# Laying out query spreads and high/low stacks by DMA instead of by TensorE in a fused attention and mixture-of-experts layer

## The chip, the cores and the metric

The kernel runs on the 8 cores of one Trainium2 chip. Each core works on 4 of the 32 sequences on its own, and nothing passes between the cores. The time is the device time of the slowest core in microseconds (us).

## The reference, cut to what matters

Per sequence: 256 rows of 128 features, 16 heads of 8 features, relative positions clipped at 64.

```python
x = x + attn(layernorm(x));  x = x + ffn(layernorm(x))
# attn
q, k, v = split(x @ W_qkv + b_qkv);  q = q / sqrt(8)
score = q . k  +  q . rel_emb_k[clip(j - i, -64, 64) + 64]
attn  = softmax(score)
ctx   = attn . v  +  attn . rel_emb_v[clip(j - i, -64, 64) + 64]
out   = ctx @ W_out + b_out
# ffn: 8 experts, the two best of a gate weigh in
out = sum_e w_e * ((silu(x @ w0_e) * (x @ w1_e)) @ wo_e)
```

## The kernel before, in words

The attention of a core is cut into 8 units: unit u is sequence b = u // 2 and one half of its heads (8 heads, in two groups of 4, called g2 = 0 and 1). A unit has 8 slots; a slot is 32 query rows of all 8 heads. So there are 64 slots, and every engine's program is one loop over slots, written out by hand. A place inside a slot is a half slot (two per slot). From slot 28 on the expert layer of the sequences that are done is laid between the attention work, one half of an expert per slot (`HALVES`), and after slot 63 the rest of it follows alone.

What a slot does: TensorE makes the logits (`scores`, two matmuls at L513 for q.k and 16 at L522 for the relative keys); VectorE takes the row maxima (L961); ScalarE takes the exponentials (L808); SyncE (SP) stores the probabilities to DRAM (`store_p`, L299, one DMA per slot); after every second slot SP reads the band around the diagonal back in rows shifted by one (`load_prel`, L309, four DMAs, after the store of the odd slot has landed). TensorE transposes the probabilities one slot later and the band five slots later (`band_transposes`, L547), and `context` follows every four slots. Thus the DMAs for slots n and n+1 stand in SP's program at slot n+2, and TensorE wants them at slot n+5. SP runs its instructions strictly in order, and issues all 192 DMAs of this loop.

What the matmuls of `scores` need for a unit: `qk`, in which each head's 8 features of q and k are stacked as high and low parts of a split fp32 number (stack: four parts of 32 rows each); `a2`, made from the query stack by GpSimd (`build_a2`, L361); and `a1`, the queries of each head laid into a block-diagonal pattern of 8 places (spread). Before the change TensorE lays both out with selection matrices: `stack(b, g)` is 4 matmuls (L465, L466), copied from the bank `lx_b` by ScalarE (`take_stack`, L748), and `spread(u, k)` is 4 matmuls (L481, L482), copied and masked by VectorE (`take_spread`, L905). There are 4 stacks and 4 spreads per sequence. Of the 32 in all, the 4 of unit 0 use other banks and run ahead of slot 0; the other 28 (14 stacks, 14 spreads) run in the loop, where the tables `PRE` and `FIRST` put them: 4 of them in the slots 0 to 5 (sequence 0), 8 in the slots 11 to 21 (sequence 1), 8 in the slots 25 to 37 (sequence 2), 8 in the slots 41 to 53 (sequence 3). One bank, `lx_b`, serves all these small steps in turn (`lx_free`).

`scores` of the first slot of a unit waits for the whole unit's `qk`, `a1` and `a2`, and everything behind it on TensorE waits with it, as an engine's program runs in order.

Of the kernel before, what the change touches and what calls it, by code (L numbers as in the profile page):

```python
# [23 lines left out]
P = 128  # L24
# [23 lines left out]
PRE = {"SUMS": -38, "NORM": -34, "ROWS_T": -30, "PROJECT": -26, "HI": -24, "LO": -22, "STACK0": -14, "VALUES": -13,  # L48
       "STACK1": -8, "SPREAD0": -6, "SPREAD1": -4, "STACK2": -2, "STACK3": 0, "SPREAD2": 8, "SPREAD3": 10}
FIRST = {("SUMS", 1): 1, ("NORM", 1): 6, ("ROWS_T", 1): 14, ("PROJECT", 1): 16, ("HI", 1): 18, ("LO", 1): 20,  # L50
         ("VALUES", 1): 19, ("STACK0", 1): 22, ("VALUES", 0): 2, ("STACK2", 0): 0, ("STACK3", 0): 4}
POST = {"CX0": -6, "CX1": 2, "CN_T": 4, "OUT_PROJ": 6, "NORM_2": 9, "XS": 10, "GATE": 12, "GE": 14, "GATE_SUM": 15, "WEIGHTS": 16}
FAR_T, FAR_P = 6, 12
# [35 lines left out]
def layer_program(nc, x, w_qkv, small, sel_in, ek_win, pick_in, w0, w1, wo, out):  # L89
    ctx = ExitStack()  # L90
    with ctx:
# [19 lines left out]
        sel8 = sb("sel8", [P, UB, GH, NG, 8, HD], F32R)  # L111
        oct16, oct8 = sb("oct16", [P, 16]), sb("oct8", [P, 8])
        head4 = sb("head4", [P, GH])
# [22 lines left out]
        a1 = sb("a1", [P, 2, S // 8, 8, GH])  # L136
        val = sb("val", [P, 2, NC, H, VS])
# [51 lines left out]

        pscr = nc.dram_tensor("pscr", [UH, NG, P, PW], F32, kind="Internal").ap()  # L190
# [21 lines left out]
        s_oct, s_masks, s_selr, s_sel8 = sem("s_oct"), sem("s_masks"), sem("s_selr"), sem("s_sel8")  # L212
# [7 lines left out]
        s_stk = [sem(f"s_stk{g}") for g in range(4)]  # L220
        s_sp_ps, s_a1, s_a2 = sem("s_sp_ps"), sem("s_a1"), sem("s_a2")
        s_a2f = [sem(f"s_a2f{i}") for i in range(NG)]
# [17 lines left out]
        def repeated(half, g2):  # L240

            heads = ident[:, R * half + GH * HD * g2:R * half + GH * HD * g2 + GH * HD]
            return heads.rearrange("p (h d) -> p h d", d=HD).unsqueeze(2).to_broadcast([P, GH, 8, HD])

# [3 lines left out]
        def after(stage_, b):  # L248
# [12 lines left out]
        BUILD_A2 = {(before(f"STACK{g}", b) // 2 + 1, g % 2): (UB * b + g // 2, g % 2)  # L261
# [7 lines left out]
        def _(sp):  # L269
# [41 lines left out]

            for slot in range(SLOTS + 1):
# [12 lines left out]
        def _(gp_):  # L325
# [27 lines left out]
            def build_a2(u, g2):  # L353
                b, half = divmod(u, UB)
                g = 2 * half + g2
                gp_.wait_ge(s_stk[g], b + 1)
                if u >= 2:
                    gp_.wait_ge(s_s, UH * (u - 1))
                for k in range(4):
# [3 lines left out]
                                      head4[:, :].unsqueeze(1).to_broadcast([P, R, GH]), ALU.mult).then_inc(s_a2, 1)  # L363
# [31 lines left out]
            for g2 in range(NG):  # L395
                gp_.tensor_copy(sel8[:, 1, :, g2, :, :], repeated(1, g2)).then_inc(s_sel8, 1)
# [36 lines left out]
        def _(pe):  # L433
# [26 lines left out]
            def stack(b, g, o=LX):  # L460
                pe.wait_ge(s_hi, b + 1)
                pe.wait_ge(s_lo, b + 1)
                rows = slice(32 * g, 32 * g + 32)
                for w in range(2):
                    mm(o[:, S * w:S * w + S], sel[rows, 2 * w, :], qk_hi[rows, b % 2, w, :], start=True, stop=False)  # L465
                    last = mm(o[:, S * w:S * w + S], sel[rows, 2 * w + 1, :], qk_lo[rows, b % 2, w, :],  # L466
                              start=False, stop=True)
                last.then_inc(s_stk_ps, 1)
                if o is LX:
                    lx_taken.append((s_stk[g], b + 1))  # L470

            def spread(u, k, o=LX):

                b, half = divmod(u, UB)
                pe.wait_ge(s_hi, b + 1)
                pe.wait_ge(s_lo, b + 1)
                if u == 1:
                    pe.wait_ge(s_sel8, NG)
                for i in range(2):
                    w = sel8[:, half, 2 * k + i, :, :, :].rearrange("p x q d -> p (x q d)")  # L480
                    mm(o[:, S * i:S * i + S], w, qk_hi[:, b % 2, 0, :], start=True, stop=False)  # L481
                    last = mm(o[:, S * i:S * i + S], w, qk_lo[:, b % 2, 0, :], start=False, stop=True)  # L482
                last.then_inc(s_sp_ps, 1)
                if o is LX:
                    lx_taken.append((s_a1, 2 * u + k + 1))
# [8 lines left out]
            def scores(slot):  # L494
# [133 lines left out]
            stack(0, 0, PT)  # L628
            stack(0, 1, RT)
            spread(0, 0, OB)  # L630
            spread(0, 1, HP[:, 0, :])

            def st_pre(hs):
# [5 lines left out]
                if hs in STACK:  # L639
                    lx_free()  # L640
                    stack(*STACK[hs])
# [3 lines left out]
                if hs in SPREAD:  # L645
                    lx_free()
                    spread(*SPREAD[hs])
# [80 lines left out]
        def _(act):  # L728
# [8 lines left out]
            def hi_parts(b):  # L737
                act.wait_ge(s_qk32, b * 2 + 2)
                if b >= 2:
                    act.wait_ge(s_stk_ps, (b - 1) * 4)  # L740
                    act.wait_ge(s_sp_ps, (b - 1) * UB * 2)
                f(qk_hi[:, b % 2, :, :], qk32[:, :, :], ACT.Copy).then_inc(s_hi, 1)

            def take_stack(b, g):
                act.wait_ge(s_stk_ps, b * 4 + g + 1)
                if b >= 2:
                    act.wait_ge(s_s, UB * UH * (b - 1))
                f(qk[:, b % 2, g, :, :], LX[:, :].rearrange("p (w s) -> p w s", w=2), ACT.Copy).then_inc(s_stk[g], 1)  # L748
# [5 lines left out]
            f(qk[:, 0, 0, 1, :], PT[:, S:2 * S], ACT.Copy).then_inc(s_stk[0], 1)  # L754
# [3 lines left out]
            def st_pre(hs):  # L758
# [4 lines left out]
                if hs in STACK:  # L763
                    take_stack(*STACK[hs])
# [93 lines left out]
        def _(dve):  # L858
# [41 lines left out]
            def take_spread(u, k, o=LX):  # L900

                dve.wait_ge(s_sp_ps, 2 * u + k + 1)
                if u >= 2:
                    dve.wait_ge(s_s, UH * (u - 1))
                V.tensor_tensor(a1[:, u % 2, :, :, 2 * k:2 * k + 2].rearrange("p o q i -> p i o q"),  # L905
# [34 lines left out]
            for g2 in range(NG):  # L940
                V.tensor_copy(sel8[:, 0, :, g2, :, :], repeated(0, g2)).then_inc(s_selr, 1)
# [8 lines left out]
            take_spread(0, 0, OB)  # L950
# [3 lines left out]
            take_spread(0, 1, HP[:, 0, :])  # L954
            V.tensor_copy(qk[:, 0, 1, 1, :], RT[:, S:2 * S]).then_inc(s_stk[1], 1)  # L955
# [116 lines left out]
            def chain(hs):  # L1072
# [17 lines left out]
                if hs in SPREAD:  # L1090
# [105 lines left out]
```

## Time and profile before

| | |
|---|---|
| time, median of 3 runs | 272.17 us (272.17 to 272.42) |
| the profiled execution | 272.51 us, of which the span of its slowest core is 270.7 us |
| spans of the 8 cores | 268.0 to 270.7 us |
| busy, of the span | TensorE 92%, its weight loads 77%, VectorE 65%, ScalarE 53%, GpSimd 33% |
| DMA engines | 40% busy, 23.4 MB moved |

Busy time of TensorE is time in which a matmul was under way; shares are averages over stages with different limits, so the stretches and the waits say more than the table. The page cuts the span into 40 slices (one is 6.8 us). Times of rows are microseconds from the start of the span, on the slowest core. "SPq" is the queue of SyncE; its rows are the instructions that issue DMAs, not the transfers.

### The profile page before, as it was taken

What the parts mean: (1) busy time and instruction counts of PE and PEld (TensorE: products, weight loads), DVE (VectorE), ACT (ScalarE), POOL (GpSimd) and SP (SyncE); (2) the same over time, 40 slices, a digit from 0 to 9 for tenths busy, and PEclk for the clock granted to TensorE, in tenths of its full rate; (3) what the DMA queues carried; (4) which work ended last, traced back from release to release, by engine and by line L of the source; (5) the groups of instructions that cost most, each with busy time, mean ns of one, the idle gap of its engine ahead of it and who ended that gap; (6) DMA issues with size and microseconds to landing.
All of it is one profiled execution on the core that took longest, in us unless ns stands there. A gap on an engine that the chain in (4) does not pass through costs nothing.

```text
span 270.7 us, 8901 instructions; the slowest of 8 cores (268.0 to 270.7 us)
## 1 busy us (share of the span) xinstructions
PE 247.8 (92%) x3470; PEld 209.1 (77%) x3470; DVE 176.2 (65%) x422; ACT 142.3 (53%) x321; POOL 89.0 (33%) x159
## 2 busy tenths in 40 slices
PE   6759979998898898999999999999999999888993
PEld 2337657786677687888998898888988889877993
DVE  4977754575576679447674686365657555379883
ACT  1135654746456475756575757575757572322220
POOL 4506999698022344702123154311111210010000
PEclk9765888999999999999999999999999999999999
DMA  6993543543455454434353444444444442000000
GB/s 120 268 281 107 114 102 74 116 118 71 101 107 118 87 105 80 75 71 91 63 91 59 88 91 96 75 90 90 73 76 88 92 92 41 2 0 4 19 2 19
DMA packets 42473, 23.40 MB, mean 86 GB/s; under 512 B 8512, under 2 KB 41664, under 8 KB 42432
## 3 DMA queue, kind: packets, MB, share of 16 engines
q1 hardware_dynamic: 42432, 22.84, 39.8%
q8 instruction: 28, 0.46, 0.8%
q14 instruction: 13, 0.11, 0.3%
HBM read 13.19 MB, written 9.63 MB: 84 GB/s over the span
## 4 chain that ended last, share of the span: by engine, by line
PE 68%; DMA 11%; DVE 10%; SPq 4%; issue 4%; ACT 2%; DVEq 0%; ACTq 0%
PE o_b L612 11%; PE pt_b L534 7%; PE s_b L522 6%; DMA pscr<-prob 6%; PE h_b L598 5%; PE rt_b L571 5%; PE s_b L513 4%; DMA prel<-pscr 4%; PE h_b L600 4%; PE h_b L599 4%; PE rt_b L547 4%; SPq L309 4%; PE rt_b L574 2%; DVE nmax L961 2%; PE lx_b L465 2%
## 5 line engine op out<-in xcount | busy, mean ns | idle before, releaser
L961 DVE TENSOR_REDUCE nmax<-s_b 128x2 f32<-128x512 f32 x50 | 34.5, 689 | 41.7 <-PE s_b L522 41.6
L808 ACT ACTIVATE prob<-s_b,nmax 128x256 f32<-128x256 f32 x100 | 42.0, 471 | 35.5 <-DVE nmax L961 35.5
L375 POOL TENSOR_TENSOR pm<-pT,tri 128x256 f32<-128x256 f32 x32 | 23.4, 732 | 91.6 <-ACT pT L816 89.7
L816 ACT ACTIVATE pT<-pt_b 128x512 f32<-128x512 f32 x64 | 38.3, 599 | 12.6 <-PE pt_b L534 11.2
L534 PE MATMUL pt_b<-small_sb,prob 128*128 128x128 f32 x256 | 39.8, 280 | 0.0
L612 PE MATMUL o_b<-wo_sb,ffn 128*128 128x128 f32 x256 | 34.2, 276 | 3.5 <-DVE resid L1053 3.4
L361 POOL TENSOR_TENSOR a<-qk,head 128x256 fp32r<-128x256 f32 x56 | 32.6, 614 | 10.1 <-ACT qk L748 10.1
L612 PEld LDWEIGHTS o_b<-wo_sb,ffn 128*128 128x128 f32 x256 | 31.2, 191 | 4.5 <-DVE ffn L1042 3.7
L598 PE MATMUL h_b<-xw_hi,w_hi 128*128 128x256 f32 x100 | 31.8, 318 | 0.0
L534 PEld LDWEIGHTS pt_b<-small_sb,prob 128*128 128x128 f32 x256 | 31.1, 146 | 0.4 <-issue 0.2
L547 PE MATMUL rt_b<-small_sb,prel 128*128 128x128 f32 x128 | 25.2, 279 | 4.2 <-DMA prel<-pscr 3.5
L824 ACT ACTIVATE rT<-rt_b 128x256 f32<-128x256 f32 x41 | 15.7, 384 | 25.2 <-PE rt_b L547 25.2
L513 PE MATMUL s_b<-qk,a 128*128 128x256 f32 x100 | 24.8, 330 | 3.8 <-DVE qk L955 3.4
L600 PE MATMUL h_b<-xw_hi,w_lo 128*128 128x256 f32 x100 | 28.2, 282 | 0.0
L599 PE MATMUL h_b<-xw_lo,w_hi 128*128 128x256 f32 x100 | 28.0, 280 | 0.0
L522 PE MATMUL s_b<-ek,a 64*32 64x72 f32 (+15 forms) x800 | 23.3, 291 | 0.0
L571 PE MATMUL rt_b<-pT,val 128*32 128x128 f32 x512 | 20.4, 275 | 1.8 <-issue 1.0
L839 ACT ACTIVATE ffn<-h_b 128x512 f32<-128x512 f32 x25 | 15.0, 601 | 11.2 <-PE h_b L600 11.2
L547 PEld LDWEIGHTS rt_b<-small_sb,prel 128*128 128x128 f32 x128 | 15.4, 142 | 6.7 <-issue 5.6
L598 PEld LDWEIGHTS h_b<-xw_hi,w_hi 128*128 128x128 f32 x100 | 18.8, 188 | 2.2 <-issue 0.7
L1036 DVE SCALAR_TENSOR_TENSOR ffn<-ffn,h_b 128x512 f32<-128x512 f32 x25 | 17.0, 681 | 5.2 <-ACT ffn L839 5.2
L1053 DVE SCALAR_TENSOR_TENSOR resid<-o_b,wf,resid 128x128 f32<-128x128 f32 x64 | 19.3, 343 | 1.3 <-PE o_b L612 1.3
(157 smaller groups left out, 489.6 us busy)
## 6 DMA issues: line engine op xcount, KB each, us to landing
prel<-pscr SPq DMA_DIRECT2D x128, 64.0 KB, 2.9
pscr<-prob SPq DMA_DIRECT2D x32, 160.0 KB, 3.0
pscr<-prob SPq DMA_DIRECT2D x16, 128.0 KB, 3.1
pscr<-prob SPq DMA_DIRECT2D x16, 96.0 KB, 3.1
prob<-w SPq DMA_DIRECT2D x1, 1024.0 KB, 11.1
ffn<-w SPq DMA_DIRECT2D x1, 1024.0 KB, 13.5
resid<-x SPq DMA_DIRECT2D x4, 128.0 KB, 5.9
out<-resid SPq DMA_DIRECT2D x4, 128.0 KB, 2.5
```

What stands on the lines that cost most here:

```text
L513: mm(o[:, g2, 0:S], a2[:, u % 2, g2, QS * n:QS * n + QS, :].rearrange("p q h -> p (q h)"), qk[:, b % 2, 2 * half + g2, 1, :], start=True, ...
L522: last = mm(o[32 * i:32 * i + 32, g2, k0:k0 + width], a1[rows, u % 2, oct_, :, :].rearrange("p q h -> p (q h)"), ek[rows, c, j0:j0 + width ...
L534: last = tr(PT[:, S * g2 + P * kc:S * g2 + P * kc + P], prob[:, v % 2, n, g2, P * kc:P * kc + P], ident)
L547: last = tr(RT[:, P * g2:P * g2 + P], prel[:, n, g2, :], ident)
L571: mm(o_of(g2, m), val[:, b % 2, kc, UH * half + GH * g2 + m, :], pT[:, k, :, g2, kc, m, :], start=(kc == 0), stop=False)
L598: mm(o_m, w01_hi[:, i, e, cols], xw_hi[:, b % 2, :], start=True, stop=False)
L599: mm(o_m, w01_hi[:, i, e, cols], xw_lo[:, b % 2, :], start=False, stop=False)
L600: last = mm(o_m, w01_lo[:, i, e, cols], xw_hi[:, b % 2, :], start=False, stop=True)
L612: last = mm(OB[:, D * c:D * c + D], act_of[j % RING][:, S * m + P * c:S * m + P * c + P], wo_sb[:, e, m, :], start=(m == 0), stop=(m == NM ...
L808: f(prob[:, u % 2, n, g2, :], logits(slot)[:, g2, 0:S], ACT.Exp, bias=nmax[:, slot % 2, g2:g2 + 1], scale=1.0).then_inc(s_exp, 1)
L816: f(pT[:, hu % 2, hp, :, :, :, :].rearrange("p x c h q -> p (x c) h q"), PT[:, :].rearrange("p (a q h) -> p a h q", a=NG * NC, h=GH), ACT. ...
L961: V.tensor_reduce(nmax[:, slot % 2, :], logits(slot)[:, :, 0:S], AX.X, ALU.max, negate=True).then_inc(s_mx, 1)
```

## The change

The stacks and spreads of unit 0 stay as they are. For all other units they become DMAs, all issued by SP inside its loop:

- A stack becomes 6 DMAs inside SBUF (`stack` in SP's program), rows of 1 or 2 KB per partition. The 14 stacks are issued by SP at slots 0, 1 (sequence 0), 11 to 14 (sequence 1), 23, 24, 26, 27 (sequence 2) and 39, 40, 42, 43 (sequence 3): 84 DMAs.
- For the spreads TensorE transposes the queries of each sequence back to rows (`query_rows`, 2 transposes), ScalarE copies them with the heads innermost (`take_queries`), SP stores them to DRAM (`store_queries`, 4 DMAs in all, at slots 1, 10, 21 and 37), and SP reads them from there into the pattern of `a1` in runs of 16 bytes (`load_queries`). A unit takes 16 such loads, each into 8 partitions with 32 runs per partition. They are issued four per slot, in the fourth to seventh slot of the unit before (3 to 6 for unit 1, 11 to 14 for unit 2, 19 to 22 for unit 3, and so on): 112 DMAs for the 7 units.
- In a slot of SP's program the order is: store of the slot's probabilities (waits for its exponentials), band loads, stack, query store, query loads.
- `scores` of units 1 to 7 waits for the landing of these DMAs.
- GpSimd clears one half of `a1` once at the start instead of making half of a selection matrix; VectorE makes one small mask more (`head_part`).

```diff
-PRE = {... "STACK0": -14, "VALUES": -13,
-       "STACK1": -8, "SPREAD0": -6, "SPREAD1": -4, "STACK2": -2, "STACK3": 0, "SPREAD2": 8, "SPREAD3": 10}
-FIRST = {... ("VALUES", 1): 19, ("STACK0", 1): 22, ("VALUES", 0): 2, ("STACK2", 0): 0, ("STACK3", 0): 4}
+PRE = {... "STACK0": -18, "VALUES": -13,
+       "STACK1": -16, "STACK2": -12, "STACK3": -10, "QROWS": -24}
+FIRST = {("QROWS", 0): 1, ("QROWS", 1): 18, ...
+         ("VALUES", 1): 19, ("STACK0", 1): 22, ("STACK1", 1): 24, ("STACK2", 1): 26, ("STACK3", 1): 28, ("VALUES", 0): 2, ("STACK2", 0): 0, ("STACK3", 0): 2}
+A1_SLOT = 3
+A2_AT = {0: (None, None, 3, 4), 1: (-3, -2, 0, 1), 2: (-6, -3, 0, 1), 3: (-6, -3, 0, 1)}
...
+        qd = nc.dram_tensor("qd", [2, S, D], F32, kind="Internal").ap()
+        def scr_queries(u, g2, place):
+            b, half = divmod(u, UB)
+            return bass.AP(qd.tensor, (b % 2) * S * D + place * D + (NG * half + g2) * GH * HD,
+                           [[GH, HD], [8 * D, S // 8], [1, GH]])
...
-        STACK = {before(f"STACK{g}", b): (b, g) for b in range(NB) for g in range(4) if b > 0 or g > 1}
-        SPREAD = {before(f"SPREAD{k}", b): (UB * b + k // 2, k % 2) for b in range(NB) for k in range(4)
-                  if b > 0 or k > 1}
+        STACK = {before(f"STACK{g}", b) // 2: (b, g) for b in range(NB) for g in range(4) if b > 0 or g > 1}
+        QROWS = {before("QROWS", b): b for b in range(NB)}
...
+            def store_queries(b):
+                sp.wait_ge(s_qr, b + 1)
...
+                sp.dma_start(qd[b % 2].rearrange("(c p) d -> p c d", p=P),
+                             qrow[:, :].rearrange("p (c d) -> p c d", c=NC)).then_inc(s_qst, 16)
+
+            def load_queries(u, g2, places):
+                if u >= 2:
+                    sp.wait_ge(s_s, UH * (u - 1))
+                sp.wait_ge(s_qst, 16 * (u // UB + 1))
+                sp.wait_ge(s_a1z, 1)
+                for q in places:
+                    rows = slice(R * g2 + HD * q, R * g2 + HD * q + HD)
+                    sp.dma_start(a1[rows, u % 2, :, q, :], scr_queries(u, g2, q)).then_inc(s_a1d[u % 2], 16)
+
+            def stack(b, g):
+                sp.wait_ge(s_hi, b + 1)
+                sp.wait_ge(s_lo, b + 1)
+                if b >= 2:
+                    sp.wait_ge(s_s, UB * UH * (b - 1))
+                rows, k = slice(32 * g, 32 * g + 32), b % 2
+                sp.dma_start(qk[0:32, k, g, :, :].bitcast(F32), qk_hi[rows, k, :, :].bitcast(F32)).then_inc(s_stk[g], 16)
...
+                sp.dma_start(qk[96:128, k, g, :, :].bitcast(F32), qk_lo[rows, k, :, :].bitcast(F32)).then_inc(s_stk[g], 16)
+
             for slot in range(SLOTS + 1):
                 if slot < UH * NU:
                     store_p(slot)
                 t = slot - 1
                 if 0 <= t < UH * NU and t % 2 == 1:
                     load_prel(t // UH, t % UH - 1)
+                if slot in STACK:
+                    stack(*STACK[slot])
+                for hs in (2 * slot - 2, 2 * slot - 1):
+                    if hs in QROWS:
+                        store_queries(QROWS[hs])
+                u, k = slot // UH + 1, slot % UH - A1_SLOT
+                if u < NU and 0 <= k < 4:
+                    load_queries(u, k // 2, range(4 * (k % 2), 4 * (k % 2) + 4))
...
+            gp_.memset(a1[:, 1, :, :, :], 0.0).then_inc(s_a1z, 1)
...
+            def query_rows(b):
+                pe.wait_ge(s_qk32, b * 2 + 2)
+                for c in range(NC):
+                    last = tr(LX[:, D * c:D * c + D], qk32[:, 0, P * c:P * c + P], ident)
+                last.then_inc(s_qr_ps, 1)
+                lx_taken.append((s_qr, b + 1))
...
                 if n == 0:
-                    pe.wait_ge(s_stk[2 * half], b + 1)
-                    pe.wait_ge(s_stk[2 * half + 1], b + 1)
-                    pe.wait_ge(s_a1, 2 * (u + 1))
+                    if u == 0:
+                        pe.wait_ge(s_stk_boot, 2)
+                    else:
+                        pe.wait_ge(s_stk[2 * half], stacked(b, 2 * half))
+                        pe.wait_ge(s_stk[2 * half + 1], stacked(b, 2 * half + 1))
+                    if u == 0:
+                        pe.wait_ge(s_a1, 2)
+                    else:
+                        pe.wait_ge(s_a1d[u % 2], 256 * ((u + 1) // 2))
...
+            def take_queries(b):
+                act.wait_ge(s_qr_ps, b + 1)
+                if b >= 1:
+                    act.wait_ge(s_qst, 16 * b)
+                f(qrow[:, :].rearrange("p (y d h) -> p y h d", d=HD, h=GH),
+                  LX[:, 0:NC * D].rearrange("p (y h d) -> p y h d", d=HD, h=GH), ACT.Copy).then_inc(s_qr, 1)
```

## Rows read from the trace of the kernel before

**Rows 1.** The page, TensorE's busy tenths and granted clock in 40 slices.
```profile
PE   6759979998898898999999999999999999888993
PEclk9765888999999999999999999999999999999999
```
**Rows 2.** Busy time by stretch (from:to, length, engines, clock, DMA share, GB/s).
```profile
18.00:29.00 11.00, 11.00 (x96) 7.91 (x97) 7.19 (x21) 4.47 (x10) 6.25 (x12) 0.50 0.51 151
39.20:42.60 3.40, 3.40 (x26) 2.47 (x25) 1.29 (x3) 1.44 (x3) 3.32 (x6) 0.50 0.47 87
118.00:224.00 106.00, 105.39 (x1619) 92.95 (x1616) 67.60 (x162) 68.33 (x160) 22.83 (x36) 1.00 0.42 82
```
**Rows 3.** Waits of TensorE over the span (who, for whom, us, times, longest).
```profile
PE rt_b L547 <- DMA prel<-pscr: 3.5, 4, 2.0
...
PE s_b L513 <- DVE qk L955: 3.4, 1, 3.4
```
**Rows 4.** Groups by line: the work removed (busy, mean ns, idle before).
```profile
L905 DVE TENSOR_TENSOR a<-lx_b,oct 128x512 f32<-128x512 f32 x14 | 15.4, 1100 | 2.4 <-PE lx_b L482 2.3
...
L748 ACT ACTIVATE qk<-lx_b 128x512 fp32r<-128x512 f32 x14 | 8.4, 597 | 1.4 <-PE lx_b L466 1.4
```
**Rows 5.** TensorE's instructions in order: one removed stack, and what follows it.
```profile
167.39 0.38 PE L465 MATMUL lx_b<-qk_hi,sel 32*128 32x256 f32 x1
...
168.05 0.39 PE L598 MATMUL h_b<-xw_hi,w_hi 128*128 128x256 f32 x1
```
**Rows 6.** Single lines: SP's issue instructions (ns, min/median/max) and time to landing.
```profile
L309 SPq DMA_DIRECT2D prel<-pscr x128: 320/431/3404, 27.3 to 225.4; - x128
...
DMA to landing us min/median/max: 1.9/2.9/5.1
```
**Rows 7.** SP's instructions in order of time (start, us, line, count).
```profile
4.08 2.28 SPq L283 DMA_DIRECT2D pscr<-zt  x4
...
20.80 6.38 SPq L299 DMA_DIRECT2D pscr<-prob  x3
```
**Rows 8.** The same in a later stretch: one store and the four band loads behind it.
```profile
119.71 0.38 SPq L299 DMA_DIRECT2D pscr<-prob  x1
120.18 1.86 SPq L309 DMA_DIRECT2D prel<-pscr  x4
```
**Rows 9.** SP's stores of slots 11, 22, 26, 42 and 54, from narrow windows.
```profile
51.95 0.59 SPq L299 DMA_DIRECT2D pscr<-prob  x1
...
81.73 0.38 SPq L299 DMA_DIRECT2D pscr<-prob  x1
...
93.04 0.38 SPq L299 DMA_DIRECT2D pscr<-prob  x1
...
148.60 0.38 SPq L299 DMA_DIRECT2D pscr<-prob  x1
...
190.50 0.38 SPq L299 DMA_DIRECT2D pscr<-prob  x1
```
**Rows 10.** First score matmuls of units 1, 2, 3, 4, 6, 7.
```profile
38.92 0.54 PE L513 MATMUL s_b<-qk,a 128*128 128x256 f32 x2
...
60.93 0.48 PE L513 MATMUL s_b<-qk,a 128*128 128x256 f32 x2
...
83.09 0.48 PE L513 MATMUL s_b<-qk,a 128*128 128x256 f32 x2
...
109.43 0.48 PE L513 MATMUL s_b<-qk,a 128*128 128x256 f32 x2
...
166.65 0.48 PE L513 MATMUL s_b<-qk,a 128*128 128x256 f32 x2
...
193.70 0.48 PE L513 MATMUL s_b<-qk,a 128*128 128x256 f32 x2
```
**Rows 11.** DMA queue over the page, and in the window 268:270.7 (packets, MB, share).
```profile
q1 hardware_dynamic: 42432, 22.84, 39.8%
...
q1 hardware_dynamic: 272, 0.13, 16.7%
```

More of the change, by code:

```diff
@@ L219, in layer_program @@
         s_hi, s_lo, s_stk_ps, s_v_ps, s_v = (sem(n) for n in ("s_hi", "s_lo", "s_stk_ps", "s_v_ps", "s_v"))
-        s_stk = [sem(f"s_stk{g}") for g in range(4)]
+        s_stk_boot, s_stk = sem("s_stk_boot"), [sem(f"s_stk{g}") for g in range(4)]
         s_sp_ps, s_a1, s_a2 = sem("s_sp_ps"), sem("s_a1"), sem("s_a2")
+        s_qr_ps, s_qr, s_qst, s_a1z = (sem(n) for n in ("s_qr_ps", "s_qr", "s_qst", "s_a1z"))
+        s_a1d = [sem(f"s_a1d{i}") for i in range(2)]
         s_a2f = [sem(f"s_a2f{i}") for i in range(NG)]
@@ L238, in layer_program, with repeated, stacked @@
             "s_h0", "s_h1", "s_th", "s_ag", "s_ug", "s_wo", "s_acc", "s_out"))
-        def repeated(half, g2):
-            heads = ident[:, R * half + GH * HD * g2:R * half + GH * HD * g2 + GH * HD]
+        def repeated(g2):
+            heads = ident[:, GH * HD * g2:GH * HD * g2 + GH * HD]
             return heads.rearrange("p (h d) -> p h d", d=HD).unsqueeze(2).to_broadcast([P, GH, 8, HD])
+        def stacked(b, g):
+            return 96 * (b + 1) if g > 1 else 96 * b
         def before(stage_, b):
@@ L355, in build_a2 @@
                 g = 2 * half + g2
[L356 removed]
+                gp_.wait_ge(s_stk[g], stacked(b, g))
+                gp_.wait_ge(s_head, 1)
                 if u >= 2:
@@ L458, in project, with stack, spread @@
                     lx_taken.append((s_qk32, b * 2 + 2))
[L460 to L462 removed]
+            def stack(g, o):
+                pe.wait_ge(s_hi, 1)
+                pe.wait_ge(s_lo, 1)
                 rows = slice(32 * g, 32 * g + 32)
                 for w in range(2):
[L465 to L466 removed]
+                    mm(o[:, S * w:S * w + S], sel[rows, 2 * w, :], qk_hi[rows, 0, w, :], start=True, stop=False)
+                    last = mm(o[:, S * w:S * w + S], sel[rows, 2 * w + 1, :], qk_lo[rows, 0, w, :],
                               start=False, stop=True)
                 last.then_inc(s_stk_ps, 1)
[L469 to L478, printed above, removed]
+            def spread(k, o):
+                pe.wait_ge(s_hi, 1)
+                pe.wait_ge(s_lo, 1)
                 for i in range(2):
[L480 to L482 removed]
+                    w = sel8[:, 2 * k + i, :, :, :].rearrange("p x q d -> p (x q d)")
+                    mm(o[:, S * i:S * i + S], w, qk_hi[:, 0, 0, :], start=True, stop=False)
+                    last = mm(o[:, S * i:S * i + S], w, qk_lo[:, 0, 0, :], start=False, stop=True)
                 last.then_inc(s_sp_ps, 1)
[L484 to L485 removed]
+            def query_rows(b):
[4 more added lines that the diff above has]
+                lx_taken.append((s_qr, b + 1))
             def values(b):
@@ L627, in _ @@
             pe.wait_ge(s_selr, NG + 1)
[L628 to L631, printed above, removed]
+            stack(0, PT)
+            stack(1, RT)
+            spread(0, OB)
+            spread(1, HP[:, 0, :])
             def st_pre(hs):
@@ L644, in st_pre @@
                     values(VALUES[hs])
-                if hs in SPREAD:
+                if hs in QROWS:
                     lx_free()
-                    spread(*SPREAD[hs])
+                    query_rows(QROWS[hs])
                 if hs == FAR_T:
```

74 lines of the change are left out of this document (38 added, 36 removed).

## The prediction

> **What bounds the kernel now.** I read the two lines of slices first, then busy time by stretch, then TensorE's waits, then SP's own rows. The slices show TensorE at 9 tenths almost throughout from slice 15 on, at full clock [rows 1]; the stretch 118 to 224 us (slots 34 to 63) has it busy 105.39 of 106.00 us [rows 2]. There TensorE is the bound, and work taken off it counts in full. Before that it is near its bound but also waits: 3.5 us for band loads, and once 3.4 us for the first unit's `qk` [rows 3]. SP, not on the page's list of engines, matters most here. One DMA costs it about 0.43 us (median 0.431) [rows 6]; from one issue to the next it is 0.47 us, a store or a band load alike: store at 119.71, first load at 120.18, four loads in 1.86 us [rows 8]. In a unit of 8 slots SP issues 8 + 16 = 24 DMAs, 11.3 us of the some 27 us that a unit takes (106 us for 30 slots is 3.5 us a slot; earlier slots are shorter). It is idle over half of the time, but only on average: the first thing to ask of this change is where its bursts lie.
>
> **What it removes.** A stack or a spread costs TensorE 4 matmuls: in the full stretch the stack at 167.39 is followed by the next work at 168.05, 0.66 us with the gap of a change of operand that would be there anyway [rows 5]; I take 0.5 us. 28 of them are 14 us; 8 transposes are added; no row of theirs is among these, but each is one matmul of a stack's four at most (0.5 / 4), so 0.9 us in all. So TensorE loses 13 us of work; 15 of the 28 steps lie in slots 28 to 53, where it is the bound: 7.3 us. VectorE loses 14 times 1.10 = 15.4 us, ScalarE 8.4 us [rows 4]; ScalarE gains 4 copies under 0.6 us. Neither is the bound, and these hide behind TensorE; if that cover went, they would be gains, not costs. `head_part` is one small reduction on VectorE ahead of slot 0: 0.3 us on the way to the first scores, no row shows it, bounds 0 and 0.6. GpSimd's memset replaces two copies and hides behind the DMAs of the start.
>
> **What it adds: 200 DMAs in SP's program,** 84 for stacks, 4 query stores, 112 query loads. No row shows such loads (16-byte runs into 8 partitions) or copies inside SBUF. SP's price for issuing one: I take 0.47 us, since 128-run band loads and 256-run stores cost the same [rows 8]. Lower bound 0.40 (a store takes 0.38 by itself [rows 8]), upper bound 0.57 (four in 2.28 us at the start [rows 7]). Below nothing is excluded, as each is an instruction that SP must execute. Landing after the end of the issue: band loads take 1.9 to 5.1 us, median 2.9, from issue [rows 6]; less the issue that is 1.5 at least and 2.5 at the median; a query load moves 4 KB, so I take 2.2, bounds 1.5 and 2.5.
>
> The new waits sit in three places. SP's queue: behind the loads stand the next store and the next band loads. TensorE: the first `scores` of units 1 to 7 waits for all 16 loads, and everything of TensorE's stands behind it; every other engine lives off those scores. And SP at slot s cannot pass the store of slot s, which waits for the exponentials of slot s. So the last four loads of a unit are issued only after the exponentials of a slot that lies two before the one that needs them.
>
> **The sum, boundary by boundary.** Need: instructions times 0.47 plus 2.2. Have: from the store that opens the burst [rows 9] to the first score matmul of the unit [rows 10].
> - Unit 1: from SP's first free moment, 20.80 [rows 7], through slot 6: 7 stores, 12 band loads, 12 stack DMAs, 1 query store, 16 loads, 48 x 0.47 = 22.6, so 43.4, landed 45.6. Needed 38.92. Late by 6.7.
> - Unit 2: sequence 1's four stacks fall on the same slots 11 to 14 as the loads: 4 + 8 + 24 + 16 = 52 issues, 24.4 + 2.2 = 26.6 us. There are 60.93 - 51.95 = 9.0. Late by 17.6, the largest term. TensorE work removed in this stretch is swallowed by the wait.
> - Unit 3: no stack nearby, so the last slot decides: store, 4 band loads, 4 loads, 9 x 0.47 + 2.2 = 6.4, against 83.09 - 81.73 = 1.4. Late by 5.1; less 1.3 for the work removed in slots 16, 20 and 21: 3.8.
> - Unit 4: slots 26 to 30 hold 5 stores, 12 band loads, 12 stack DMAs and 16 loads, 45 x 0.47 + 2.2 = 23.4, against 109.43 - 93.04 = 16.4. Late by 7.0.
> - Unit 6: the same burst in slots 42 to 46: 23.4 against 166.65 - 148.60 = 18.1. Late by 5.3.
> - Unit 7: last slot, 6.4 against 193.70 - 190.50 = 3.2; late by 3.2, less three removed steps, 1.5: 1.7. Unit 5 has the same shape: 3.2 less 1.3, 1.9.
>
> Sum: 6.7 + 17.6 + 3.8 + 7.0 + 1.9 + 5.3 + 1.7 = 44.0 us. Two small terms go with it. After TensorE had waited 3.4 us ahead of slot 0 [rows 3], its granted clock was 0.50 (the 1.2 GHz level) over 18 to 29 us, and again for 3.4 us at 39.2, behind a wait for band loads of up to 2.0 us [rows 2, 3]. Such a stretch costs half its length, 1.7 us for the short one. Seven waits of 2 to 18 us will bring some; where SP paces the next burst it costs nothing, so I take +5 (bounds 0 and 12). Against it, the 3.5 us for band loads [rows 3] mostly vanish into the new waits: -3. Net +46.
>
> The profiled execution takes 272.5 (span 270.7 and 1.8 around it), 0.3 above the median of 272.2; the forecast is 272.2 + 46 = 318.
>
> The same sum at 0.40 and 1.5 gives 2.6 + 13.3 + 2.4 + 3.1 + 0.6 + 1.5 + 0.4 = 23.9, so 296. At 0.57 and 2.5 it gives 11.8 + 23.1 + 4.9 + 11.8 + 3.1 + 10.1 + 2.9 = 67.7, with clock 6 more: 346.
>
> **Rivals.**
> 1. The queue takes it. If issuing were cheap, or hidden in SP's idle half, only TensorE's saving would be left: 7.3 us in slots 28 to 53 and some 5 of the other 6 before: 272.2 - 12 = 260. It speaks for it that SP is idle over half of a unit. It decides at the burst of slots 11 to 14: 40 new issues would have to fit in 9.0 us beside 12 old ones and the landing, (9.0 - 5.6 - 1.5) / 40 = 0.05 us each; the cheapest issue of the trace is 0.320 [rows 6]. The Trainium skill, "DMA: Bandwidth & Descriptors", section "Issuing engines are not separate DMA queues", says that the issue time on a sequencer is usually small relative to the DMA itself; for one DMA the rows agree (0.43 against 2.9 us), and by that rule the sum would be this rival's. It does not hold for 16 or 40 in a row.
> 2. The transfer of the short runs, not their issue, is the limit. A packet costs 39.8% x 16 x 270.7 us / 42432 = 41 ns on the page's mean, and 16.7% x 16 x 2.7 us / 272 = 27 ns in an undisturbed store of 512-byte runs [rows 11]. A unit's loads are 16 x 256 = 4096 runs. If all 16 DMA engines share them, 256 runs at 27 to 41 ns are 7 to 10 us per engine and fit behind SP's 16 issues nearly. If a load into 8 partitions uses only 8 engines, it is 512 runs, 13.8 us at 27 ns; beside the 0.42 that is busy already [rows 2] that is 13.8 / 0.58 = 24 us for loads whose slots last some 14, so some 10 us late at each of seven boundaries, 17.6 at unit 2: 272 + 6 x 10 + 18 = 350. No row shows a 16-byte run; that each packet moves 1/32 of the bytes speaks against it. The page named above has in its section "Why a DMA increments its semaphore by 16 and not by 1" that a DMA uses the largest number of engines up to 16 that divides the slowest dimension of both sides, here 8. No row here shows such a load, but by that rule the 8-engine case would be the one that counts.
> 3. The price per issue is right but the boundaries are softer: SP gets ahead, or TensorE makes up after a wait, since slots before 28 are partly bound by latency. That halves the terms of units 3 to 7 (20 us to 10) and those of 1 and 2 by a fifth: 272 + 46 - 15 = 303. It is inside the range.
> 4. The change does nothing that can be measured: gains and waits would have to cancel.
>
> **How the numbers follow.** Forecast with its bounds 0.64, rival 2 0.14, rival 3 0.14, rival 1 0.05, rival 4 0.01, anything else slower 0.02. The range 292 to 348 leaves out rival 1, 4 and nearly all of rival 2. Slower by over 0.2% (about what a measurement of this kernel can tell from no change): 0.94; faster 0.05; same 0.01.
>
> **What would show it.** In the changed profile: SP issuing without a pause from slot 11 to slot 14, 52 DMAs in about 24 us; TensorE's largest wait at L513's counterpart for the landing of `a1`, about 7, 18, 4, 7, 2, 5 and 2 us at the seven boundaries; DMA share above 0.43 but below 0.8; slots between boundaries a little shorter than before; stretches of half clock behind the longest waits. Were SP's issues near 0.1 us, or `a1` landed before its unit, the forecast is wrong from the first term; were SP idle while TensorE waits for `a1`, it is rival 2.

## The result, and the profile after

The changed kernel takes 359.85 us (median of 4 runs, 357.76 to 360.24) against 272.3 us of the kernel before beside it: 1.319 times as long, 95% interval 1.314 to 1.325. It is slower, as forecast, but by 87.6 us and not by 46: outside the range of 292 to 348.

The page of the changed kernel (core 3, span 358.3 us): busy tenths of TensorE, its granted clock and the DMA engines in 40 slices of 9.0 us.

```profile
PE   6483609930079529951699699933998799998895
...
PEclk9659676975559958995599969995899899999998
DMA  6963542332322533334224433243244232400000
```

The row of nines of [rows 1] is gone: TensorE stands nearly still in slices 6, 10, 11 and 19, and its clock falls to half behind many of these holes. The DMA engines' busy share is lower than before (34.6% of the span against 39.8%). TensorE's waits (who, for whom, us in total, times, longest):

```profile
PE s_b L576 <- issue: 41.5, 6, 9.3
PE rt_b L610 <- DMA prel<-pscr: 21.7, 5, 7.3
PE s_b L576 <- DMA a<-qd: 19.7, 1, 19.7
```

L576 is the first score matmul, L513 before; "issue" is here the same wait for the query loads, six times, for which the trace names no releaser. In [rows 3] there was no such wait, and band loads cost 3.5 us. Each wait over 1 us of the two kinds, in order of time (the bracket is the idle time before the matmul):

```profile
38.27 0.48 PE L610 MATMUL rt_b<-small_sb,prel 128*128 128x128 f32 x1 [7.26 <-DMA prel<-pscr]
...
53.40 0.77 PE L576 MATMUL s_b<-qk,a 128*128 128x256 f32 x2 [9.04 <-issue]
...
79.48 0.66 PE L610 MATMUL rt_b<-small_sb,prel 128*128 128x128 f32 x2 [5.68 <-DMA prel<-pscr]
...
100.70 0.55 PE L576 MATMUL s_b<-qk,a 128*128 128x256 f32 x1 [19.70 <-DMA a<-qd]
...
132.49 0.77 PE L576 MATMUL s_b<-qk,a 128*128 128x256 f32 x2 [9.35 <-issue]
...
163.41 0.66 PE L610 MATMUL rt_b<-small_sb,prel 128*128 128x128 f32 x2 [5.87 <-DMA prel<-pscr]
...
173.01 0.77 PE L576 MATMUL s_b<-qk,a 128*128 128x256 f32 x2 [8.09 <-issue]
...
206.34 0.55 PE L576 MATMUL s_b<-qk,a 128*128 128x256 f32 x1 [3.07 <-issue]
...
237.84 0.41 PE L610 MATMUL rt_b<-small_sb,prel 128*128 128x128 f32 x2 [2.00 <-DMA prel<-pscr]
...
247.32 0.55 PE L576 MATMUL s_b<-qk,a 128*128 128x256 f32 x1 [8.63 <-issue]
...
279.66 0.47 PE L576 MATMUL s_b<-qk,a 128*128 128x256 f32 x2 [3.33 <-issue]
```

The seven L576 rows are the seven unit boundaries, 61.2 us in all, and unit 2's is the largest, as the forecast has it. The four L610 rows, 20.8 us of the 21.7, are in no term of it. Now SP's own instructions in slots 11 to 14, the burst ahead of unit 2 (L315 store, L325 band loads, L354 to L359 stack copies, L345 query loads):

```profile
68.27 0.41 SPq L315 DMA_DIRECT2D pscr<-prob  x1
68.78 0.52 SPq L354 DMA_DIRECT2D qk<-qk_hi  x1
69.35 0.57 SPq L355 DMA_DIRECT2D qk<-qk_hi  x1
69.97 1.18 SPq L356 DMA_DIRECT2D qk<-qk_lo  x1
...
73.11 2.15 SPq L345 DMA_DIRECT2D a<-qd  x4
75.36 0.42 SPq L315 DMA_DIRECT2D pscr<-prob  x1
75.88 1.84 SPq L325 DMA_DIRECT2D prel<-pscr  x4
77.81 0.52 SPq L354 DMA_DIRECT2D qk<-qk_hi  x1
...
96.43 2.15 SPq L345 DMA_DIRECT2D a<-qd  x4
98.69 0.41 SPq L315 DMA_DIRECT2D pscr<-prob  x1
```

There is no pause: 52 issues from 68.27 to 98.58, 30.3 us, and 2.1 us later, at 100.70, TensorE starts. A band load is as before 0.47 us from the next, a query load 0.55, a stack copy 0.62. SP is the bound here; the question is how much of the 88 us each part owes.

A natural experiment lies in the cores. Single line L345 on core 2 and on core 3 (ns, min/median/max):

```profile
L345 SPq DMA_DIRECT2D a<-qd x112: 265/361/499, 36.1 to 265.2; - x112
...
L345 SPq DMA_DIRECT2D a<-qd x112: 265/486/1458, 35.8 to 277.1; - x112
```

Every even-numbered core issues a query load in 361 ns, every odd one in 486 (medians). Band loads cost both the same (426 and 424 ns on these two), stores 381 and 413 ns. 112 x 0.125 = 14.0 us of SP's time, and 64 x 0.03 = 2 us; the spans of the even cores are 343.7 to 346.3 us, of the odd ones 355.6 to 358.3, some 12 us apart. In the kernel before, and with the stacks alone (below), there is no such order. The same program with 0.1 us more per query load is slower by most of it.

### The profile page after: what moved, and what is told of

It reads as the page before. It is cut to its first block, busy times and chain, and to the rows that moved or that the text cites. A ratio compares the mean times of both kernels' runs of the same rounds, so it can differ in the third digit from the quotient of the medians.

```text
span 358.3 us, 8880 instructions; the slowest of 8 cores (343.7 to 358.3 us)
## 1 busy us (share of the span) xinstructions
PE 252.2 (70%) x3366; PEld 209.4 (58%) x3366; DVE 162.7 (45%) x409; ACT 137.7 (38%) x311; POOL 88.6 (25%) x158
## 3 DMA queue, kind: packets, MB, share of 16 engines
q1 hardware_dynamic: 77120, 27.50, 34.6%
## 4 chain that ended last, share of the span: by engine, by line
PE 52%; SPq 17%; issue 16%; DVE 7%; DMA 5%; ACT 2%; POOL 0%; DVEq 0%; ACTq 0%; POOLq 0%
PE o_b L675 8%; PE pt_b L597 6%; PE s_b L585 5%; PE s_b L576 5%; PE rt_b L634 4%; PE rt_b L610 4%; PE h_b L661 4%; SPq L325 4%; DMA prel<-pscr 3%; PE h_b L663 3%; PE h_b L662 3%; SPq L345 3%; SPq L355 2%; DVE nmax L1028 2%; PE rt_b L637 2%
## 5 line engine op out<-in xcount | busy, mean ns | idle before, releaser
L1028 DVE TENSOR_REDUCE nmax<-s_b 128x2 f32<-128x512 f32 x50 | 34.6, 691 | 133.0 <-PE s_b L585 133.0
L576 PE MATMUL s_b<-qk,a 128*128 128x256 f32 x100 | 28.1, 367 | 65.6 <-issue 41.5
L576 PEld LDWEIGHTS s_b<-qk,a 128*128 128x128 f32 x100 | 17.9, 224 | 69.9 <-issue 63.0
L597 PE MATMUL pt_b<-small_sb,prob 128*128 128x128 f32 x256 | 43.8, 299 | 1.6 <-ACT pT L880 1.4
L610 PE MATMUL rt_b<-small_sb,prel 128*128 128x128 f32 x128 | 27.8, 302 | 24.2 <-DMA prel<-pscr 21.7
L419 POOL TENSOR_TENSOR a<-qk,head_part 128x256 fp32r<-128x256 f32 x56 | 32.5, 614 | 17.6 <-DMA qk<-qk_lo 17.6
L597 PEld LDWEIGHTS pt_b<-small_sb,prob 128*128 128x128 f32 x256 | 34.1, 156 | 3.1 <-issue 1.5
L661 PE MATMUL h_b<-xw_hi,w_hi 128*128 128x256 f32 x100 | 33.6, 336 | 0.9 <-DVE ffn L1103 0.7
L610 PEld LDWEIGHTS rt_b<-small_sb,prel 128*128 128x128 f32 x128 | 16.6, 153 | 27.7 <-issue 19.4
L662 PE MATMUL h_b<-xw_lo,w_hi 128*128 128x256 f32 x100 | 29.1, 291 | 0.0
L585 PE MATMUL s_b<-ek,a 64*32 64x72 f32 (+15 forms) x800 | 25.3, 314 | 0.0
L634 PE MATMUL rt_b<-pT,val 128*32 128x128 f32 x512 | 22.6, 300 | 1.5 <-issue 1.5
L662 PEld LDWEIGHTS h_b<-xw_lo,w_hi 128*128 128x128 f32 x100 | 20.0, 200 | 0.0
```

What stands on the lines that cost most here:

```text
L576: mm(o[:, g2, 0:S], a2[:, u % 2, g2, QS * n:QS * n + QS, :].rearrange("p q h -> p (q h)"), qk[:, b % 2, 2 * half + g2, 1, :], start=True, ...
L585: last = mm(o[32 * i:32 * i + 32, g2, k0:k0 + width], a1[rows, u % 2, oct_, :, :].rearrange("p q h -> p (q h)"), ek[rows, c, j0:j0 + width ...
L597: last = tr(PT[:, S * g2 + P * kc:S * g2 + P * kc + P], prob[:, v % 2, n, g2, P * kc:P * kc + P], ident)
L610: last = tr(RT[:, P * g2:P * g2 + P], prel[:, n, g2, :], ident)
L634: mm(o_of(g2, m), val[:, b % 2, kc, UH * half + GH * g2 + m, :], pT[:, k, :, g2, kc, m, :], start=(kc == 0), stop=False)
L661: mm(o_m, w01_hi[:, i, e, cols], xw_hi[:, b % 2, :], start=True, stop=False)
```

## The experiments

Theory A: the time that SP needs to issue the DMAs is what costs. Theory B: the transfers. Others come as they are named. Times of runs of one call stand beside the same kernel before, 270.97 us in the first, 271.02 in the second, 271.9 and 271.2 in the last two.

**Query loads alone.** The stacks go back to TensorE, SP loses their 84 copies:

```diff
-                if slot in STACK:
-                    stack(*STACK[slot])
```

> Query loads by DMA as in the changed kernel, stacks back on TensorE as before; nothing of the computation is left out. Theory A (SP's issue time is the bound, with the prices of the changed kernel's trace: 0.55 us from one query load to the next): the burst of slots 11 to 14 shrinks from 52 to 28 issues, the wait ahead of unit 2 falls from 19.7 to about 10 us, units 4 and 6 to about 4 us, while units 3, 5 and 7 keep theirs; 302 to 322 us. Theory B (the 16-byte transfers are what is slow): the boundaries stay as late as they are, 345 to 360 us. Theory C (the copies inside SBUF are the whole harm): back to 265 to 275 us.

Measured: 330.2 us, ratio 1.220 (1.214 to 1.225), above A's 302 to 322. TensorE's wait for the loads is 42.1 us, for band loads 7.0:

```profile
PE s_b L559 <- issue: 42.1, 7, 9.3
PE rt_b L593 <- DMA prel<-pscr: 7.0, 4, 3.1
```

Unit 2's wait fell from 19.7 to 8.2 us, while unit 3's stayed at 9.35. So A has the waits nearly as they came and the total too low. C falls, and B's 345 to 360 is missed by 15 us; this run does not show yet that what is left is not the transfers.

**Stacks alone.** The spreads go back to TensorE, SP loses the query stores and loads:

```diff
-                u, k = slot // UH + 1, slot % UH - A1_SLOT
-                if u < NU and 0 <= k < 4:
-                    load_queries(u, k // 2, range(4 * (k % 2), 4 * (k % 2) + 4))
```

> Stacks by DMA as in the changed kernel, spreads back on TensorE and VectorE as before. Nothing of the computation is left out. Theory A: there is no wait for a landing right behind its issue (the copies have 2 or more slots of slack), so what is left is that the band loads are issued late behind 12 or 24 copies at 0.62 us each: waits for band loads of 10 to 16 us in all, less 7 us of TensorE work removed, 276 to 286 us. Theory B: no short runs, so nothing is lost and TensorE's saving shows, 264 to 269 us. Theory C: 340 us or more.

Measured: 299.6 us, 28.6 above the kernel before (1.106). All three expectations missed it. The two parts add up: 59.3 and 28.6 are 87.9, the whole change's 87.6. What the stacks cost TensorE is mostly a wait for band loads, 29.1 us in nine places. The copies themselves are waited for once, by way of GpSimd, which makes `a2` from them (3.5 us, at unit 2):

```profile
PE s_b L536 <- POOL a L383: 3.5, 1, 3.5
```

How the band loads come late is seen in SP's rows behind slot 14 (L304 store, L314 band loads), and in TensorE's row that waited:

```profile
77.49 1.06 SPq L304 DMA_DIRECT2D pscr<-prob  x2
81.41 1.74 SPq L314 DMA_DIRECT2D prel<-pscr  x4
```

```profile
85.65 0.66 PE L570 MATMUL rt_b<-small_sb,prel 128*128 128x128 f32 x2 [5.28 <-DMA prel<-pscr]
```

The late store of slot 15 goes out with that of slot 16 in 77.49 to 78.55. Then SP, late as it is, idles for 2.9 us, as the band loads must wait for the landing of slot 15's store; they are out at 83.15 and TensorE goes on at 85.65. A late store is followed by two landings in a row, its own and that of the band loads.

**Long runs.** The same 112 loads in the same places, but one run per partition; the pattern of `a1` is left unmade:

```diff
-                    sp.dma_start(a1[rows, u % 2, :, q, :], scr_queries(u, g2, q))
+                    sp.dma_start(a1[rows, u % 2, 4 * q:4 * q + 4, :, :].rearrange("p o q h -> p (o q h)"),
+                                 qd[(u // UB) % 2, HD * q:HD * q + HD, :])
```

> The changed kernel with the same 112 query loads at the same places of SP's program, but each moves one run of 512 bytes into each of its 8 partitions instead of 32 runs of 16 bytes: same bytes, same count of DMAs, 8 packets in place of 256. The pattern of a1 is then not the right one. Theory A: the time stays within 3% of the changed kernel's 360 us, the issues still take 0.45 to 0.55 us each; if fewer runs make an issue cheaper it shows in the issue times and the time falls by that alone. Theory B: it falls to 300 us or below.

Measured: 345.7 us, ratio 1.277 (1.257 to 1.297), 14 us or 4% below the changed kernel where A had at most 3%, and far from B's 300. The issue got cheaper (core 2, then core 3), by 66 ns on both, 7.4 us for 112:

```profile
L345 SPq DMA_DIRECT2D a<-qd x112: 261/295/1868, 32.9 to 251.2; - x112
...
L345 SPq DMA_DIRECT2D a<-qd x112: 263/420/2090, 35.6 to 262.7; - x112
```

Ahead of unit 2 the last of its loads ends at 95.30 and the score starts at 96.86, 1.6 us behind it, in place of 2.1:

```profile
93.39 1.91 SPq L345 DMA_DIRECT2D a<-qd  x4
```

```profile
96.86 0.77 PE L576 MATMUL s_b<-qk,a 128*128 128x256 f32 x2 [18.43 <-DMA a<-qd]
```

Half a microsecond at each of seven boundaries is 3.5 us more. So short runs have a price, about 11 of the 14 us by these two, most of it in the issue; the wait of 18.43 us stays.

**Warm clock.** Dummy matmuls fill TensorE's waits for the loads:

```diff
+                if n == 0 and u > 0:
+                    pe.wait_ge(s_exp, NG * (before_on_logits(slot) + 1))
+                    for _ in range(WARM[u]):
+                        mm(o[:, 0, :], zeros[:, 0:P], zeros[:, :], start=True, stop=True)
```

> The changed kernel with dummy matmuls on TensorE (32, 80, 36, 32, 12, 32 and 13 of 512 bf16 columns, for units 1 to 7) ahead of the wait for the query loads, into the bank that the first scores of the unit then overwrite. They take about as long as the wait, so they fill it and move nothing else. Theory D (some 20 us of the 88 us are TensorE at half clock behind its waits, which adds to what SP costs): half-clock time falls well below 100 us, and the time to 335 to 350 us. Theory A alone (SP paces, the clock is hidden behind it): 357 to 364 us.

Measured: 349.9 us, ratio 1.293 (1.264 to 1.321), at the edge of D's range. The clock's slices:

```profile
PEclk9999699967999999987999999989999999999999
```

The mean granted clock of the slowest core rose from 0.835 to 0.958 of full speed, and the time fell by 10 us, by the ratios by 0.027 or 7 us; the intervals overlap, so half clock costs somewhere between nothing and 16 us, with 7 to 10 the likeliest. At least some 71 of the 88 us are not the clock.

**Query loads on ScalarE's queue,** stacks on TensorE:

```diff
-                    sp.dma_start(a1[rows, u % 2, :, q, :], scr_queries(u, g2, q))
+                    act.dma_start(a1[rows, u % 2, :, q, :], scr_queries(u, g2, q))
```

> As the run with the query loads alone (stacks on TensorE), but ScalarE issues the 112 query loads, two behind its exponentials and two at the end of each of the same slots; SP keeps only the four query stores. The transfers are the same. Theory A (the queue that issues them is the cause): SP's queue is as free as before, so the waits for band loads vanish, and what is left is that the last two loads of a unit are issued at the end of the slot two before their use: 266 to 288 us, from 330. Theory B (the landing or the short runs are the cause, whichever engine issues): 315 us or more.

Measured: 292.9 us, ratio 1.079 (1.073 to 1.085), from 330.2: 37 us gone with the transfers unchanged, which is not B. But 22 are left, 5 above A's upper end. The waits for the loads are 8.9 us in place of 42.1 (8.3 on core 3), and a new one stands under them, for ScalarE's copy of a stack, late because ScalarE has the loads to issue as well:

```profile
PE s_b L546 <- issue: 8.9, 5, 2.8
PE lx_b L493 <- ACT qk L781: 4.5, 1, 4.5
```

**Stacks spread evenly.** The 84 copies on SP, 3 to 5 per slot instead of 6:

```diff
-                if slot in STACK:
-                    stack(*STACK[slot])
+                for part in PARTS.get(slot, []):
+                    stack_part(*part)
```

> As the run with the stacks alone by DMA, with the same 84 copies issued by SP, but spread over more slots: 3 per slot in ten slots ahead of sequences 2 and 3, 5 per slot in slots 11 to 15 for sequence 1, 4 per slot in slots 0 to 2. Theory A-burst (what costs is a burst that makes the store of an odd slot late, and with it the band load that must wait for that store's landing): the shifts at sequences 2 and 3 (8 and 4 us) vanish, 278 to 291 us. Theory A-total (the number of issues counts, wherever they lie): 296 to 303 us.

Measured: 287.05 us, ratio 1.058 (1.053 to 1.064), within A-burst's 278 to 291: from the first score of slot 24 to the end it loses 2.1 us against the kernel before where the six-fold bursts lost 12.5. What is left arises mostly ahead of slot 24, where 24 copies still fall on 5 slots; 5.8 us of it are one wait at unit 2 for the `a2` that GpSimd makes from the copies.

**Dummy issues.** The kernel before, with 8 tiny DMAs to an unused place where a stack's copies would be:

```diff
+                if slot in BURST:
+                    for i in range(8):
+                        rows = slice(32 * (i % 4), 32 * (i % 4) + 32)
+                        sp.dma_start(spare[BURST[slot] + i], zt[rows, 0:16]).then_inc(s_spare, 16)
```

> The kernel before, nothing moved, with 8 tiny DMAs (32 rows of 64 bytes to an unused place of DRAM) issued by SP at each of the 14 places where the changed kernel issues the 6 copies of a stack: about the same time of SP's (8 x 0.47 = 3.8 us against 6 x 0.62 = 3.7). Theory A (the issue alone does the harm): the run with the stacks alone, 299.6 us, plus the TensorE work that is not saved here, 299 to 308 us. Theory B (the copies' traffic, or waits for their landing, does it): 271 to 278 us.

Measured: 296.9 us, ratio 1.095 (1.086 to 1.104), 25.8 us for DMAs that move 2 KB each and that no engine but SP knows of (SP waits for them once, at the end). A's 299 to 308 is missed by 2, B's 271 to 278 by 19. SP's rows in slots 13 and 14:

```profile
65.99 3.72 SPq L325 DMA_DIRECT2D spare<-zt  x8
69.81 0.38 SPq L303 DMA_DIRECT2D pscr<-prob  x1
70.28 1.85 SPq L313 DMA_DIRECT2D prel<-pscr  x4
72.18 3.68 SPq L325 DMA_DIRECT2D spare<-zt  x8
```

Nor do the transfers land later: a band load lands 2.4 us after its issue (median), 2.9 in the kernel before and 2.2 in the changed one. This shows A for the stacks: the issue alone, at 0.47 us, does nearly all of the harm.

**Query loads on ScalarE, stacks on SP** (both edits above together).

> The changed kernel with the query loads issued by ScalarE as in the run above and the stacks by SP. Theory A: the two parts add, so the time is that of the stacks alone, 300 us, give or take what the loads on ScalarE cost beside (0 to 12 us): 294 to 312 us. Theory B: 335 us or more.

Measured: 304.8 us, ratio 1.124 (1.113 to 1.134), in A's range. Only the engine that issues the loads was changed (with it, their place inside the slot), and 54 of the 88 us are gone.

**Query loads on SP, 8 per slot in two slots** in place of 4 per slot in four:

```diff
-                if u < NU and 0 <= k < 4:
-                    load_queries(u, k // 2, range(4 * (k % 2), 4 * (k % 2) + 4))
+                if u < NU and 0 <= k < 2:
+                    load_queries(u, k, range(8))
```

> As the run with the query loads alone on SP (330 us), with the 16 loads of a unit issued 8 per slot in the fourth and fifth slot of the unit before, instead of 4 per slot in the fourth to seventh: the same count, landed two slots earlier. Theory A1 (the loads hurt mainly because the last four are issued behind the exponentials of the slot two before their use, so they land 3 us or more too late at every unit): TensorE's wait for the loads falls from 42 to below 15 us; the longer burst gives some of it back as waits for band loads; 298 to 315 us. Theory A2 (the count of issues per unit is what matters): 325 to 335 us.

Measured: 299.8 us, ratio 1.106 (1.098 to 1.113), from 330.2 with as many issues: half of the loads' harm was where they stood.

```profile
PE rt_b L593 <- DMA prel<-pscr: 12.3, 4, 5.4
PE s_b L559 <- issue: 12.2, 5, 3.6
```

The wait for the loads fell by 30 us, that for band loads rose by 5. Both are as A1 has them.

**Late only.** The kernel before, with the spreads of units 4 to 7 by DMA from ScalarE, three loads per slot in the first six slots of the unit before:

```diff
+                u_, k_ = slot // UH + 1, slot % UH
+                if 4 <= u_ < NU and 3 * k_ < 16:
+                    load_queries(u_, range(3 * k_, min(16, 3 * k_ + 3)))
```

> The kernel before, with only the spreads of units 4 to 7 (slots 29 to 53) by DMA: ScalarE issues their loads, three per slot at the end of the first six slots of the unit before. Theory A (what costs is lateness, in slots where the queue or the landing cannot keep up; the saving of TensorE is real): 8 spreads of 0.5 us are saved, 2 x 2 transposes added, and nothing waits: 3 to 4 us below the kernel before, 0.985 to 0.99 of it. Rival E (TensorE's saving does not show, as ScalarE's issue time of 8 us per unit delays the exponentials): 1.00 to 1.02 of it.

Measured: 271.3 us, ratio 0.999 (0.9965 to 1.002): the same time. A's 0.985 to 0.99 is missed; Rival E's 1.00 to 1.02 starts inside the interval.

**Late, both parts.** As before, and the stacks of sequences 2 and 3 on SP, two copies per slot:

```diff
+                    PARTS.setdefault(UB * UH * b - 10 + n // 2, []).append(part)
...
+                for part in PARTS.get(slot, []):
+                    stack_part(*part)
```

> As the run above, and the stacks of sequences 2 and 3 by DMA too, issued by SP two per slot over twelve slots, so that SP is busy some 2.6 us of a slot of 3.5 us. Theory A: another 8 x 0.5 us of TensorE saved, so 6 to 8 us below the kernel before, 0.972 to 0.98 of it. Rival F (even two copies per slot make a band load late now and then): 0.99 to 1.01.

Measured: 269.9 us, ratio 0.994 (0.991 to 0.998): faster than both kernels, by a quarter of what A has for it, and in Rival F's range.

**Late, copies where SP has no band loads:**

```diff
-                    PARTS.setdefault(UB * UH * b - 10 + n // 2, []).append(part)
+                    PARTS.setdefault(UB * UH * b - 9 + 2 * (n // 4), []).append(part)
```

> As the run with the spreads of units 4 to 7 and the stacks of sequences 2 and 3 by DMA (0.994 of the kernel before), but the copies are issued four at a time in the slots in which SP has no band loads, instead of two in every slot; same copies, same TensorE program. There TensorE still waited 6.9 us for band loads, since the copies stood between a store and the loads that wait for its landing. Theory A (the chain store, landing, band load is what a queue must not make late): the waits for band loads fall to 2 to 4 us and the time to 0.98 to 0.99 of the kernel before. Rival G (the waits come from the fuller queue or from traffic as such): 0.99 to 1.00.

Measured: 269.3 us, ratio 0.993 (0.990 to 0.996); the wait for band loads is 4.9 us in place of 6.9. A's 2 to 4 us and 0.98 to 0.99 are missed, and the time is in Rival G's range; it doesn't tell itself apart from the run above. It is the fastest kernel of the study by its median, 1.9 us below the one before.

## Why the prediction was right or wrong

The bound, SP's issue time, was right; one of the paths by which it costs was left out, and the size with it: slower by 87.6 us where 46 was forecast. By its own steps:

- **SP without a pause from slot 11 to 14, its bursts the bound:** right, and shown three ways: dummy issues alone cost 25.8 us, another queue for the same transfers takes 37 us back, and the cores with dearer issues are the slower ones.
- **0.47 us per issue for everything:** wrong for the copies inside SBUF (0.62, above the upper bound of 0.57) and somewhat for the query loads (0.55 in a burst on the slowest core; 0.50 later). Single issues of 1.1 to 2.1 us come on top. The burst ahead of unit 2 took 30.3 us, not 24.4; the one ahead of unit 4, from its store at slot 26, is longer by the same cause. Landing after the last issue was 2.1 us, where the sum has 2.2: right.
- **The seven boundary waits:** the sum has 6.7, 17.6, 5.1, 7.0, 3.2, 5.3, 3.2 us ahead of the deduction of removed work, 48.1; measured are 9.0, 19.7, 9.4, 8.1, 3.1, 8.6, 3.3, 61.2. Units 5 and 7, where the last slot alone decides, came out as computed. Unit 3 is the term that was misread: "no stack nearby, so the last slot decides". Its own burst does. SP's rows ahead of it on the slowest core:

```profile
115.28 0.38 SPq L315 DMA_DIRECT2D pscr<-prob  x1
115.76 2.07 SPq L345 DMA_DIRECT2D a<-qd  x4
...
128.36 1.97 SPq L345 DMA_DIRECT2D a<-qd  x4
130.43 0.41 SPq L315 DMA_DIRECT2D pscr<-prob  x1
```

  Its 29 DMAs take from 115.28 to 130.33, 15 us without a rest, and TensorE, which had run out of work 9.35 us earlier, goes on at 132.49.
- **The band loads:** the step that failed most. The prediction names them as queued behind the new issues and then gives them -3 us, "mostly vanish into the new waits". They grew from 3.5 to 21.7 us, and to 29.1 with the stacks alone. The sum followed only the new transfers to their deadline, and not the old ones behind them, whose chain (store, landing, issue of four, landing) passes through SP twice. What it had named as queued behind the loads was not carried into the sum. Against the forecast's -3 that is 21 of the 42 us that were missed; the boundary waits are 13, and the other 8 are the clock, the saving and small waits together.
- **The clock:** taken as +5. The time that warm matmuls give back is 7 to 10 us, with an interval that holds 5 too. In TensorE's busy time it is more: 252.2 us in the changed kernel, 294.6 in the warm run, of which 56.8 are the dummies, so 237.8, or 14 less. Where SP paces, a part of that is hidden.
- **TensorE's saving, 13 us, of which the sum takes off 4.1:** the price of 0.5 us a step was about right, but the time did not follow it. The kernel before, and late, both parts (16 steps less, 4 transposes more):

```profile
PE 247.8 (92%) x3470; PEld 209.1 (77%) x3470; DVE 176.2 (65%) x422; ACT 142.3 (53%) x321; POOL 89.0 (33%) x159
```

```profile
PE 240.6 (89%) x3410; PEld 201.3 (75%) x3410; DVE 165.5 (61%) x415; ACT 138.9 (52%) x315; POOL 89.9 (33%) x159
```

  TensorE's busy time fell by 7.2 us, where 16 x 0.5 less the transposes is 7.5. Of spans of 270.7 and 269.2 us its idle time is 22.9 and 28.6: 5.7 us more, nearly all of it two waits (band loads 6.9 in place of 3.5, exponentials 3.0 in place of 0.4). So the work was saved, and new waits took three quarters of it back.
- **Rival 1** (260 us, the queue takes it) was wrong: the Trainium skill's sentence, "DMA: Bandwidth & Descriptors", section "Issuing engines are not separate DMA queues", that issue time is usually small relative to the DMA itself, holds for one DMA here (some 0.5 against 2 us) and not for forty in a row. The same section says that issuing from another engine saves the sequencer's time only, and this is just what the run on ScalarE's queue shows: 37 us of it.
- **Rival 2** (350 us, transfers of short runs) has the nearest number and the wrong cause. The queue's row of the changed kernel, and that of the run with long runs:

```profile
q1 hardware_dynamic: 77120, 27.50, 34.6%
```

```profile
q1 hardware_dynamic: 49344, 27.50, 31.6%
```

  0.346 x 16 x 358.3 less 0.316 x 16 x 342.7 is 251 us of engine time for 27776 packets fewer: 9 ns for a run of 16 bytes, a third of the 27 taken. The queue of ScalarE, which in its run carries the query loads alone, says the same: 5.4% of 16 x 290.4 us over its packets is 8.5 ns.

```profile
q10 hardware_dynamic: 29568, 0.46, 5.4%
```

  No run here shows how many engines such a load uses; even 512 runs on one engine are 4.6 us a unit at 9 ns. Short runs cost where they are issued and half a microsecond of landing, not on the DMA engines.
- **Rival 3** (303 us, softer boundaries) was wrong too: the boundaries were harder than the sum, not softer.
- **Two of the signs** did not come: the DMA share is 0.35 and not above 0.43, and the slots between boundaries are not shorter (unit 4's eight take 30.3 us up to the next wait, 28.2 before).
- **The range** took its upper end from the bounds of two prices and let nothing stand for a chain that had been left out.

Added up on the slowest core, the span grew by 87.6 us. TensorE's idle time grew by 83.2 of them, of which the two kinds of waits are 79.4 (61.2 + 21.7 - 3.5). Its busy time grew by 4.4, from 247.8 to 252.2, although some 13 us of work had gone: by these numbers the rest of its work took some 17 us longer, with the mean granted clock at 0.835 in place of 0.962. That split of the 4.4 is an estimate; the 83.2 and the 4.4 are read from the two pages.

## What to carry to other kernels

Before moving work to DMA, lay the issuing engine's instructions out slot by slot at 0.45 to 0.6 us each and look for the slots in which they exceed the slot's length; an issuer that is idle half of the time on average says nothing. Then follow what was queued there already: where a load must wait for the landing of a store, a late issue of the store costs two landings in a row. The same DMAs cost less when they are spread or moved to another queue: the query loads on ScalarE 22 us in place of 59, the stacks at 3 to 5 copies per slot 16 us in place of 29, and two or three DMAs per slot on each of two queues, in the late units alone, nothing. What they save on the busiest engine should be measured on a part of the change first: here its busy time fell as computed, and the time by a quarter of that.

## What the runs showed of the hardware that was not expected

- Issuing a DMA inside SBUF of 32 rows costs 0.51 to 0.59 us, a band load of 128 runs or a store of 256 runs 0.38 to 0.43, a load into 8 partitions 0.36 or 0.49.
- That last price depends on the core: 361 ns on every even-numbered core, 486 on every odd one, with runs of 16 bytes; 295 and 420 with one run per partition. It is the same 125 ns both times. From ScalarE's queue it is 346 to 376 against 458 to 507. Band loads show no difference (423 to 427 ns on all cores); in the changed kernel a store costs some 30 ns more on an odd core, a copy inside SBUF 15 ns less. The cause is open.
- A run of 16 bytes takes a DMA engine about 9 ns.
